# ScalarE's copy of B for chunk 2 moved ahead of the next state's decays, in the first sequence of a Mamba-style mixing layer

## The edit

In the 16 units of the first sequence (`b == 0`) ACT copies B of chunk 2 for the next unit directly behind B of chunk 1, ahead of the next unit's decays of chunk 0 and of the tasks of `early`. In the other three sequences the order is as before. The instructions are the same ones, with the same waits.

```diff
                 decays(u, 2)
                 if more:
                     copy_b(u + 1, 1)
+                    if b == 0:
+                        copy_b(u + 1, 2)
                     decays(u + 1, 0)
                 early(b, n)
                 if more:
-                    copy_b(u + 1, 2)
+                    if b > 0:
+                        copy_b(u + 1, 2)
                     decays(u + 1, 1)
                 late(b, n)
```

## The program it belongs to

```python
B, L, _ = x.shape                       # 4 sequences, 512 tokens
D, N = A_log.shape                      # 384 channels, 16 states
p = jnp.einsum('bld,od->blo', xn, W_in)
z = p[..., :D]
u = p[..., D:2 * D]
dth = p[..., 2 * D:2 * D + R]
Bpar = p[..., 2 * D + R:2 * D + R + D * N].reshape(B, L, D, N)
Cpar = p[..., 2 * D + R + D * N:].reshape(B, L, D, N)
u = causal_conv(u) + conv_b             # 4 taps
dt = jnp.clip(jax.nn.softplus(dth @ W_dt.T + dt_bias), DT_MIN, DT_MAX)
dA = jnp.exp(dt[..., None] * A)
dBu = (dt * u)[..., None] * Bpar
h_t = dA_t * h_{t-1} + dBu_t            # scan over tokens
y_t = (C_t * h_t).sum(-1)
y = y + u * Dskip
```

## The kernel as it stood

| | before |
|---|---|
| median of 3 runs | 1520.59 us (1518.88 to 1523.98) |
| profiled execution | 1517.7 us, its span 1515.9 us |
| busy over the span | DVE 87%, PE 79%, POOL 76%, ACT 65%, PEld 37% |
| mix | about 851 to 1425 us; its first sequence about 865 to 1030 us |
| 865 to 930 us (65 us) | DVE 63.19, PE 53.26, ACT 43.07, POOL 41.93 us busy |
| 930 to 965 us (35 us) | DVE 30.54, PE 26.57, ACT 23.42, POOL 16.53 us busy |
| 965 to 1006 us (41 us) | DVE 39.81, PE 34.08, POOL 32.46, ACT 28.18 us busy |

### Profiler output for the unedited kernel

One profiled execution on the slowest core, in us unless ns is written; L12 is line 12 of the kernel. 1 busy time (PEld: TensorE's weight loads), 2 busy tenths in 40 slices (PEclk: granted clock), 3 DMA queues, 4 the chain that ended last, 5 costly groups with the idle time before them and its releaser, 6 DMA issues.

```text
span 1515.9 us, 14071 instructions
## 1 busy us (share of the span) xinstructions
PE 1202.3 (79%) x4109; PEld 557.0 (37%) x4136; DVE 1313.3 (87%) x1423; ACT 989.1 (65%) x1684; POOL 1152.9 (76%) x604
## 2 busy tenths in 40 slices
PE   4776786778868787679666778799998999899765
PEld 1322433324333243233323433244444534354443
DVE  2888889889888898888999899998788878979878
ACT  4786676776866767667457666666675567547465
POOL 6879788798796987978977266598679668978632
PEclk9899899899998998999988899899999999999888
DMA  5421122120211212102300122100000000010001
GB/s 80 153 94 50 30 86 69 67 92 27 95 59 31 82 70 77 66 21 95 112 21 21 42 69 78 42 22 0 1 1 1 0 1 1 0 32 10 1 1 42
DMA packets 22846, 69.85 MB, mean 46 GB/s; under 512 B 4297, under 2 KB 8465, under 8 KB 18577
## 3 DMA queue, kind: packets, MB, share of 16 engines
q1 hardware_dynamic: 22000, 67.38, 12.8%
q0 software_dynamic: 768, 1.57, 0.9%
HBM read 67.11 MB, written 1.84 MB: 45 GB/s over the span
## 4 chain that ended last, share of the span: by engine, by line
PE 28%; DVE 25%; POOL 16%; issue 15%; ACT 9%; POOLq 3%; DVEq 2%; ACTq 1%; DMA 0%
DVE hs L1180 4%; POOL dbu L514 4%; POOL dbu L473 4%; PE ps L1691 4%; DVE decay L1180 3%; DVE arena L1185 3%; POOL arena L481 3%; PE ps L1820 3%; PE ps L1821 2%; PE ps L1822 2%; PE ps L1824 2%; PE ps L1823 2%; PE ps L1666 2%; POOL decay L473 2%; POOLq L461 2%
## 5 line engine op out<-in xcount | busy, mean ns | idle before, releaser
L679 ACT ACTIVATE ps<-delta,tok_par 128x512 f32<-128x512 f32 x384 | 257.1, 685 | 141.2 <-DVE decay L1180 92.3
L514 POOL TENSOR_TENSOR dbu<-xdt,decay 128x512 f32<-128x512 f32 x192 | 250.8, 1318 | 91.3 <-ACT decay L955 90.2
L473 POOL TENSOR_TENSOR dbu<-xdt,arena 128x1536 f32<-128x1536 f32 x85 | 300.4, 3534 | 0.2 <-issue 0.2
L1691 PE MATMUL ps<-arena,ident 128*128 128x512 f32 x512 | 269.9, 654 | 7.0 <-DVE arena L1185 6.9
L1389 DVE TENSOR_TENSOR_SCAN hs<-ps,dbu 128x512 f32<-128x512 f32 x192 | 228.1, 1210 | 9.2 <-ACT ps L947 6.7
L955 ACT ACTIVATE decay<-ps,rmax 128x512 f32<-128x512 f32 x192 | 130.7, 681 | 100.1 <-PE ps L1824 95.6
L947 ACT ACTIVATE ps<-delta,mix_par 128x512 f32<-128x512 f32 x192 | 131.8, 686 | 72.0 <-DVE hs L1389 68.2
L1180 DVE TENSOR_TENSOR_SCAN hs<-ps,dbu 128x512 f32<-128x512 f32 x129 | 149.0, 1206 | 12.1 <-ACT ps L679 11.6
L1180 DVE TENSOR_TENSOR_SCAN decay<-ps,dbu 128x512 f32<-128x512 f32 x129 | 148.9, 1205 | 9.4 <-ACT ps L679 7.4
L1691 PEld LDWEIGHTS ps<-arena,ident 128*128 128x128 f32 x512 | 103.9, 207 | 123.4 <-issue 113.9
L1685 PE MATMUL ps<-arena 128*128 128x512 bf16 x101 | 42.5, 420 | 133.3 <-DVE arena L1185 133.1
(11 more groups left out here) (308 smaller groups left out, 2806.1 us busy)
## 6 DMA issues: line engine op xcount, KB each, us to landing
arena<-b_scratch SPq DMA_DIRECT2D x32, 1024.0 KB, 4.8
wstage<-in_mix_pieces SPq DMA_DIRECT2D x35, 384.0 KB, 3.1
arena<-in_mix_pieces SPq DMA_DIRECT2D x10, 768.0 KB, 4.4
wstage<-in_mix_pieces SPq DMA_DIRECT2D x6, 768.0 KB, 4.3
out<-h SPq DMA_DIRECT2D x4, 384.0 KB, 2.6
arena<-in_L_tok_in_proj_w SPq DMA_DIRECT2D x2, 576.0 KB, 5.6
xdt<-in_mix_pieces SPq DMA_DIRECT2D x1, 768.0 KB, 6.4
arena<-in_ffn_in SPq DMA_DIRECT2D x1, 768.0 KB, 5.6
```

Of the source, the lines that this page charges most:

```text
L473: g.tensor_tensor(dbu_slot(i), xdt_t, row.to_broadcast([P, NC, T]), ALU.mult).then_inc(s("dbu_done"), 1)
L514: g.tensor_tensor(dbu[:, u % 2, c, :], xdt_m[:, c, :], b_m[:, c, :], ALU.mult).then_inc(s("m_dbu_done"), 1)
L679: A(bank(decay_bank(n, c)), delta2[:, it % 2, c, :], ACT.Exp, scale=A_tok[:, it // SEQS, c, n:n + 1]).then_inc(s("decay_ready"), 1)
L1691: last = mm(bank(c), ident[:, :], prod[:, n % 2, c, :], start=False, stop=n == NS - 1)
```

## Expected

DVE was taken to set the pace in the first sequence; about 4.9 us of waits for the tap and 0.3 us of overlap gave 1520.6 + 5.2 = 1525.8 us, range 1520.5 to 1530.

## Measured

The kernel became slower, on the side and for the main reason that was forecast, and by about twice the sum of 5.2 us.

The account below looks back on a forecast made before the run.

Parts of the forecast that it names:

- the sum of 5.2 us: Whole kernel: forecast slowdown, from about 4.9 us of DVE waits for the first tap and 0.3 us of overlap.
- The waits for the tap: First sequence, DVE's taps: ACT's first tap comes later by 2.2 us at n=6, 0.5 at n=7, 2.2 at n=8.
- Nothing gave the delay back: Behind states 6 to 8: DVE is busy 19.91 of 20 us, so the delay of about 4.9 us stays.
- The way to the other side: Earlier POOL products free DVE's weight splits of overlaps, POOL and TensorE catch up the taps' delay: about 1518 us.
- the slack that was claimed: Elsewhere in the first sequence: decays 0 come up to 2 us later without cost, as DVE first works through its products.
- the overlap of POOL's products with DVE's work: Where the copy comes earlier (n=5, 10): POOL starts sooner and can overlap DVE's weight splits, priced at 0.3 us.

## Afterwards

### Why the prediction had the right side and mechanism, and where its sum was short

The main cause of the slowdown is that ACT, which runs its instructions in order, now stands still for a row that TensorE finishes two groups of matmuls later, and that the first tap of the next sequence's convolution, for which DVE waits, stands behind that copy at n = 6, 7 and 8. With the order changed at these three states alone the kernel took 5.2 us more than before (ratio 1.0030, 1.0017 to 1.0043), about half of the 10 us of the whole change (1.0064). With the tap put ahead of the copy at the same three states, and the decays of chunk 0 still late, the ratio was 1.0006 (0.9996 to 1.0016). The smaller causes are DVE instructions that took longer while POOL ran a product (about 2 us) and scans that waited for decays of chunk 2 (1.4 us).

**The waits for the tap were sized right in their sum.** The prediction counted 2.2 us at n=6, 2.2 at n=8 and 0.5 at n=7, 4.9 us in all, by shifting ACT's order over TensorE's times of before. In the trace DVE's idle time ahead of the taps rose from 3.62 to 8.58 us, by 4.96. State by state it was 2.46, 1.65 and 0.85 us, so n=8 was put too high and the other two too low; that the total fits to 0.1 us is in part luck. At n=6 ACT sat idle for 1.47 us ahead of the copy of chunk 2, which started at 936.72 us, though TensorE had ended the row that the first tap needs at 932.9 us. The Trainium skill, "PSUM — Partial Sum Buffer", section "Engine vs sequencer instructions", calls the queues of ScalarE, VectorE and GpSimd strict FIFO. The trace agrees: in these 1.47 us ACT started nothing that stands behind the waiting copy.

**Nothing gave the delay back.** The prediction said so because DVE is busy for 19.91 of 20 us behind these states. From the head product (DVE's product of chunks 0 and 1 with C) of n=8 to that of n=15 the sequence even lost another 0.72 us, and all that follows took 488.2 us in place of 487.7. The way to the other side that it named, a gain by other overlaps and a delay caught up, did not happen.

**Decays 0 had the slack that was claimed, decays 2 did not.** No scan waited for the decays of chunk 0, which the change puts behind the copy of chunk 2. Three scans of chunk 2 did wait for their decays, at n=4, 8 and 11: 0.41, 0.79 and 0.38 us, where before one wait of 0.19 us was seen (that of 1.3 us at n=0 stands in both), so 1.39 us more. ACT takes these decays behind the small tasks of the unit before, which ended later; what delayed them at n=4 and n=11 stays open. At n=8 the chain goes round over TensorE. At n=7 TensorE stood idle for 3.4 us, until DVE had added the taps; its projection of z then ran at half speed, with matmuls 0.43 us apart in place of 0.22, and ACT's copy of z, ahead of the next copies and decays, waited 4.25 us for it, before 2.61. The granted clock between the head products of n=5 and n=8 fell from 0.95 to 0.84. With the tap put ahead of the copy at n = 6 to 8 alone, DVE did not wait for the tap at n=7 and the scan at n=8 still waited 0.78 us, so this wait doesn't depend on where the tap stands. The prediction took TensorE's times from the kernel before and put the waits for decays 2 at nothing.

**The term that was mis-sized is the overlap of POOL's products with DVE's work.** The prediction gave it 0.3 us in all. In the first six states alone DVE's weight splits took 21.5 in place of 20.3 us and its two f16 subtractions at n=1 4.28 in place of 3.72 us, 1.8 us together. With the change at n=5 alone one split went from 0.99 to 1.97 us and the step of that unit from 10.52 to 11.50 us, because POOL's product of chunk 2 had moved onto it: this one overlap costs about three times what was set aside for all of them. Behind n=8 it went both ways: the splits took 1.8 us less, while a softplus step and the clipping of delta took 1.0 and 0.7 us more. The Trainium skill, "SBUF — State Buffer", section "SBUF: two separate sides", says that a VectorE instruction with two SBUF inputs and a GpSimd instruction that reads SBUF take a shared pair of ports in turn, each for its whole length. The 0.99 and 1.97 us agree with that: the split took 0.98 us longer, most of the 1.25 us that a product of POOL's took there.

**The sum.** 4.96 us of waits for the tap, 1.39 us of waits for decays 2 and about 2.1 us of longer DVE work make 8.5 of the 8.58 us by which the first sequence grew in the trace. The forecast of 1525.8 us was 5.2 us over before, the measured change 9.7 us by the ratio and 10.4 us between the medians; the measured 1529.6 us lies just inside the range, which went to 1530. Of the 4.5 to 5.2 us that the forecast was short the trace names 3.3. The rest stays open: the changed kernel's profiled run is its shortest, and the other five, 2.6 to 3.8 us longer, were not traced. The change at all states but 6 to 8 cost 2.9 us (ratio 1.0021, 1.0011 to 1.0030) and was forecast at 0.3.

### What to carry to other kernels

An engine that works in order pays for an early place with everything behind it: before an instruction is moved ahead, look up when its input is ready, and count the idle time against the first instruction behind it for which another engine waits. Here that is the tap, and the move gained nothing in return, since DVE was not waiting for the products that came earlier. And when a product comes forward on POOL, look what DVE runs at that time: with two engines at work at once, longer instructions on DVE were about 2 of the 8.6 us that the first sequence lost in the trace.

### What the runs showed of the hardware that was not expected

Kernels in which TensorE stood idle for the same 3.7 us ahead of the same matmuls of n=6 went to half speed and came back at different times. With the change at n=5 alone about eight matmuls started 0.43 us apart before the step went back to 0.22; with the change at every n but 6, 7 and 8 it was about twelve, and DVE's wait for the tap was 3.54 us in place of 2.58. In the changed kernel five matmuls came 0.22 us apart first and then eight 0.43 us apart. A unit that nothing was changed in moved by about 1 us that way, which is as much as many a change is meant to bring. The eight matmuls with the change at n=5 alone, and the first one back at full speed:

```profile
929.97 0.61 PE L1824 MATMUL ps<-xr_pad,arena 128*128 128x512 f16 x1 [3.70 <-DVE tokbuf L1400]
930.37 0.64 PE L1825 MATMUL ps<-xr_pad,arena 128*128 128x512 f16 x1
...
932.93 0.58 PE L1826 MATMUL ps<-b_sb,arena 128*128 128x512 f16 x1
933.34 0.38 PE L1827 MATMUL ps<-b_sb,arena 128*128 128x512 f16 x1
```

An instruction of 128x8 elements was hit as hard as a long one. With the tap ahead of the copy at n = 6 to 8 alone, one tiny DVE operation took 1.10 us, where the same operation took 0.17 us before, while POOL ran a product of 1.27 us:

```profile
945.07 1.10 DVE L1221 TENSOR_TENSOR ln_stat<-ln_stat 128x8 f32<-128x8 f32 x1
...
944.87 1.27 POOL L514 TENSOR_TENSOR dbu<-xdt,decay 128x512 f32<-128x512 f32 x1
```
